# A convolution and four-layer MLP on eight cores: slots of gate weights, result sums and two loads moved

## What was changed

The gate's weights rotate through six slots in place of four; the new two lie in the last four row blocks of arrays S3 and S1, and their first loads wait until those cells are free. Result sums of row blocks 0 to 11, not 0 to 7, are made in the gate, and those of 12 to 15 in the first step of the first hidden layer; the counts that this layer waits for follow. w3's scale is loaded ahead of the ninth of the 16 tiles of w3, not behind them. The second pass's weight sums and x1 sums are made at tiles 2 and 4 of w3's second half, not 3 and 5.

```diff
--- before.py
+++ after.py
@@ -24,7 +24,7 @@
 NIC = D // 128
 NB = 16
 NSLOT = 3
-GSLOT = 4
+GSLOT = 6
 HST = NB * 4
 KPASS = NOG + 2 * HST
 
@@ -232,7 +232,8 @@
 
 
 
-    slots = [wq[i][:] for i in range(NSLOT)] + [R[:, S4, 12:16, :].rearrange("p b c -> p (b c)")]
+    slots = [wq[i][:] for i in range(NSLOT)]
+    slots += [R[:, a, 12:16, :].rearrange("p b c -> p (b c)") for a in (S4, S3, S1)]
     gs = [[gsa[:, i, :] for i in range(3)],
           [gsb[:, 0, :], gsb[:, 1, :], R[:, S7, 12:14, :].rearrange("p b c -> p (b c)")]]
     e0, e1 = ([Rf[:, a, 3, i * 512:(i + 1) * 512] for a in S6] for i in range(2))
@@ -240,7 +241,10 @@
     def slot_of(k):
 
         j = k % KPASS
-        return j % GSLOT if j < NOG else (j - NOG) % NSLOT
+        if j >= NOG:
+            return (j - NOG) % NSLOT
+        r = j // 2
+        return 2 * (r if r < 2 else (0, 2, 1)[(r - 2) % 3]) + j % 2
 
     def loaded(k):
 
@@ -502,7 +506,7 @@
                             (e[:, 2048:2560], S7), (e[:, 1536:2048], S6[p]))
                         if rr == 0:
 
-                            t.wait_ge(s_gsum, p * 10 + (4, 8, 9, 10)[q])
+                            t.wait_ge(s_gsum, p * 13 + min(4 * q + 4, 13))
                         for j, (w, a) in enumerate(products):
                             if q == 0:
 
@@ -910,7 +914,7 @@
                     gate_wsum(p, r + 1)
                 else:
                     wsum(p * 2 * HST)
-                if 0 < r <= 8:
+                if 0 < r <= 12:
                     gate_sums(p, r - 1)
                 if n == 0:
                     normal(NT - 1)
@@ -928,8 +932,8 @@
                     st = (p * 2 * NB + rr) * 4 + q
                     if st + 1 < (p + 1) * 2 * HST:
                         wsum(st + 1)
-                    if rr == 0 and q < 2:
-                        sums_of(p, slice(4 * q + 8, 4 * q + 12))
+                    if rr == 0 and q == 0:
+                        sums_of(p, slice(12, 16))
                     if rr == NB - 1 and q in (1, 2):
                         usum(p, q - 1)
                     if rr == NB and q in (0, 1):
@@ -942,12 +946,12 @@
                     m = p * 16 + dh * NTP + tl
                     if dh == 0:
                         v.wait_ge(s_res[tl], 16 * (p + 1))
-                    if p + 1 < NP and dh == 1 and tl in (3, 5):
-                        if tl == 3:
+                    if p + 1 < NP and dh == 1 and tl in (2, 4):
+                        if tl == 2:
                             for i in range(4):
                                 v.wait_ge(s_x1T[i], 16 * (p + 2))
                             gate_wsum(p + 1, 0)
-                        x1_sums(p + 1, (tl - 3) // 2)
+                        x1_sums(p + 1, (tl - 2) // 2)
                     v.wait_ge(s_pw3, m + 1)
                     z = (ta, tbb)[m % 2] if m % 16 >= 14 else (c4, c3)[m % 2]
                     v.tensor_mul(z, bank(tl), s3b[:, cols]).then_inc(s_y, 1)
@@ -1268,12 +1272,23 @@
             if k == 0:
 
                 g.wait_ge(s_lo, len(split))
-            if k == GSLOT - 1:
-
-                g.wait_ge(s_ab, NT - 1)
-            elif slot_of(k) == GSLOT - 1 and k % KPASS == GSLOT - 1:
-
-                g.wait_ge(s_out[1], 32 * (k // KPASS))
+            p, j = k // KPASS, k % KPASS
+            if j == 3:
+
+                if p == 0:
+                    g.wait_ge(s_ab, NT - 1)
+                else:
+                    g.wait_ge(s_out[1], 32 * p)
+            elif j in (6, 7):
+
+                if p > 0:
+                    g.wait_ge(s_out[j - 1], 32 * p)
+                elif j == 6:
+                    for i in range(2):
+                        g.wait_ge(s_pbst[i], 16)
+                else:
+                    for i in range(2):
+                        g.wait_ge(s_x1fst[i], 16 * ((NM - 1 - i) // NXF + 1))
             u = before(k)
             if u is not None:
 
@@ -1295,9 +1310,10 @@
             for j in range(HST):
                 load_slot(k + NOG + HST + j, h2_h[j, :, :])
             for j, (a, q) in enumerate(W3CELL):
+                if j == 8:
+                    g.dma_start(s3b[:], s3b_h).then_inc(s_s3b, 16)
                 g.wait_ge(s_step, last_step(p, q))
                 g.dma_start(R[:, a, 4 * q:4 * q + 4, :], w3_h[j, :, :].rearrange("p (b c) -> p b c", b=4)).then_inc(s_w3[j], 16)
-            g.dma_start(s3b[:], s3b_h).then_inc(s_s3b, 16)
 
     with nc.Block() as block:
         block.tensor(tensor_program)
```

## The program it belongs to

```python
# x: (4, 4096, 1024), filt: (2048,), D = 1024, HID = 4096; weights are ternary, scales per output row
x = layernorm(x + causal_conv(x, filt))            # along the sequence, by FFT
h = silu((x @ w1.T) * s1) * ((x @ w2.T) * s2)      # the gate
h = gelu((h @ h1.T) * sh1)                         # exact gelu, 4096 x 4096
h = gelu((h @ h2.T) * sh2)                         # exact gelu, 4096 x 4096
x = layernorm(x + (h @ w3.T) * s3)
```

## The kernel as it stood

| | us |
|---|---|
| time before, median of 3 runs | 2419.78 (2417.29 to 2458.66) |
| the profiled execution, its own time | 2419.37 |
| its span (slowest core) | 2417.8 |
| PE busy | 2367.3 (98%) |
| DVE busy | 1367.8 (57%) |
| ACT busy | 550.4 (23%) |

### One profiled run, no edit

The page is one execution under the profiler, slowest core; times in us unless marked ns, Lnnn a source line. Parts: engine busy times, 40 slices in busy tenths (PEclk is TensorE's granted clock), DMA queues, the critical chain, the costliest instruction groups (busy, mean ns, idle before and its releaser), DMA issues.

```text
span 2417.8 us, 30615 instructions; the slowest of 8 cores (2408.1 to 2417.8 us)
## 1 busy us (share of the span) xinstructions
PE 2367.3 (98%) x10724; PEld 1066.5 (44%) x10942; DVE 1367.8 (57%) x2129; ACT 550.4 (23%) x835; POOL 188.5 (8%) x359
## 2 busy tenths in 40 slices
PE   9999899999999999999999999999999999999998
PEld 4444334444444444444444344444444444444443
DVE  8997666644444844444417776654545754545416
ACT  5333444211111111111101445211111111111100
POOL 0000000000000000000110000000000000000100
PEclk9999999999999999999999999999999999999999
DMA  7676454455555555555694444445545444545591
GB/s 216 203 194 130 68 82 78 79 88 87 88 87 88 88 88 87 88 87 88 101 208 110 90 77 88 80 87 88 88 87 89 87 88 87 88 87 88 100 195 70
DMA packets 86597, 247.57 MB, mean 102 GB/s; under 512 B 24096, under 2 KB 24096, under 8 KB 86448
## 3 DMA queue, kind: packets, MB, share of 16 engines
q0 software_dynamic: 51008, 185.69, 45.4%
q1 hardware_dynamic: 35440, 59.91, 8.2%
HBM read 404.95 MB, written 20.97 MB: 176 GB/s over the span
## 4 chain that ended last, share of the span: by engine, by line
PE 86%; DMA 5%; DVE 4%; DVEq 2%; issue 2%; ACT 0%; SPq 0%; POOL 0%; ACTq 0%; POOLq 0%
PE pp L530 64%; PE pp L445 11%; PE pp L553 5%; PE pp L324 2%; PE pp L325 2%; PE pp L326 2%; DMA s3b_sb<-s3b 2%; DMA wq<-w 1%; DMA R<-w 1%; DMA stg<-x 1%; DVEq L954 1%; DMA x1f<-Pb 0%; DVE Rf L955 0%; DVE Rf L867 0%; DVEq L921 0%
## 5 line engine op out<-in xcount | busy, mean ns | idle before, releaser
L530 PE MATMUL pp<-R,ws 128*128 128x512 bf16 x5018 | 1139.8, 379 | 5.4
L530 PEld LDWEIGHTS pp<-R,ws 128*128 128x128 bf16 x5120 | 500.9, 98 | 604.4 <-issue 0.5
L816 DVE TENSOR_TENSOR ws<-wq 128x512 bf16<-128x512 bf16 x256 | 108.4, 424 | 674.7 <-PE pp L530 333.6
L530 PE MATMUL pp<-R,wq 128*128 128x512 bf16 x2007 | 480.0, 379 | 2.2
L530 PEld LDWEIGHTS pp<-R,wq 128*128 128x128 bf16 x2048 | 200.4, 98 | 241.6
L1151 ACT ACTIVATE tb<-pp 128x512 f32<-128x512 f32 x64 | 38.2, 598 | 1043.7 <-PE pp L530 1011.1
L1286 POOL DMA_DIRECT2D wq<-h x256 | 135.7, 530 | 1429.2 <-PE pp L530 1295.7
L1092 ACT ACTIVATE R<-tb,scl_sb 128x512 bf16<-128x512 f32 x256 | 177.4, 718 | 227.8 <-DVE tb L847 190.8
L553 PE MATMUL pp<-R 128*128 128x512 bf16 x1003 | 220.1, 379 | 1.1
L445 PE MATMUL pp<-R,wq 128*128 128x512 bf16 x752 | 178.6, 381 | 1.6 <-ACT Rf L1105 0.7
L819 DVE TENSOR_TENSOR ws<-wq 128x1024 bf16<-128x1024 bf16 x256 | 175.2, 685 | 0.0
(11 more groups left out here) (122 smaller groups left out, 1676.7 us busy)
## 6 DMA issues: line engine op xcount, KB each, us to landing
wq<-h POOLq DMA_DIRECT2D x256, 512.0 KB, 5.4
wq<-w POOLq DMA_DIRECT2D x48, 512.0 KB, 6.4
R<-w POOLq DMA_DIRECT2D x48, 512.0 KB, 17.2
stg<-x SPq DMA_DIRECT2D x22, 1024.0 KB, 7.0
Rf<-x1f SPq DMA_DIRECT2D x16, 512.0 KB, 24.5
out<-Rf SPq DMA_DIRECT2D x32, 256.0 KB, 2.2
x1b<-x1b SPq DMA_DIRECT2D x16, 256.0 KB, 6.6
x1f<-x1f SPq DMA_DIRECT2D x8, 512.0 KB, 7.4
```

The source lines that it names most:

```text
L530: mm = t.matmul(bank(7 * rr + j), w[:, b * 128:(b + 1) * 128], R[:, a, 4 * q + b, :], start=q == 0 and b == 0, stop=q == 3 and b == 3)
L816: v.tensor_add(e[:, 0:512], quad(0, 1), quad(3, 4))
```

## On the chip

Run time went down by 1.0%.

| | before | after |
|---|---|---|
| median of all runs, us | 2420.13 | 2394.94 |
| profiled execution, its own time | 2419.37 | 2393.78 |
| span of the slowest core | 2417.8 | 2392.2 |
| spans of the eight cores | 2408.1 to 2417.8 | 2389.7 to 2392.2 |

The ratio of after to before is 0.9897, 95% interval [0.988, 0.9914]: 1.0% faster, about 25 us.

What follows compares the result with a forecast made beforehand. TensorE bounds the kernel, 2367.3 of 2417.8 us busy. Some 9 us (first gate), some 4 (second), about 1 (ScalarE's copy) and about 1.5 (clock dip) total about 15 us: 2404 us, range 2394 to 2415.

Steps and rivals of the forecast that it cites:

- VectorE's wait for w3's scale is off the path: At L553 TensorE shows no wait to give back, so VectorE's 102 us of waiting there is off the path.
- 6 to 8 us for a landing: Gate's weight loads: six slots give about 12 us more, above the 6 to 8 us that a landing takes.
- Some 9 of the other 12.1 us of the first gate: First gate, TensorE's waits for VectorE's additions at L867 besides the store's: some 9 of 12.1 us come back.
- The 6.3 us wait for the store stays: First gate, at about 240 us: TensorE's 6.3 us wait follows a store's landing that VectorE waits for, and stays.
- 4 of the second gate's 6.5 us: Around and in the second gate: some 4 of TensorE's 6.5 us of waits for VectorE's additions come back.
- About 1 of the 2.3 us: Start of the second gate: about 1 of TensorE's 2.3 us wait for ScalarE's copy comes back.
- The dip at 269 us: First gate: the clock's dip to 0.84 after the wait at 269 us costs about 1.5 us and should go.
- Result sums of four more row blocks fit: In the gate: once the waits vanish, a row block has room for the 2 us of sums four more blocks get.
- The way to the slower side that the prediction named: Both gates: four more row blocks' sums delay L867's additions more than landings did, about 2430 us; slower by over 2%: 1%.

## Looking back

### Why the prediction was right, and where its terms were too small

The forecast was 2404 us, 2394 to 2415, within 2%; measured were 2394.94 us, less than 1 us inside the range, which is luck. The main mechanism was right. The gain was 25 us where 15 were forecast, because four terms of the sum were too small, and one reading, that VectorE's wait for w3's scale is off the path, was wrong.

**The main cause.** The gate's weights were loaded into a slot only once the row block two before had been read, and landed while VectorE already waited for them, 50 us in the first gate. VectorE works in order, so the addition that TensorE needs came late. Six slots load one row block (12 us) earlier. The forecast took 6 to 8 us for a landing; those on the path of the first gate took 7.9 to 9.5 us, which 12 us still cover. With the slots alone in the old kernel it took 2395.7 us (middle of the undisturbed runs), 0.75% under the kernel before on the same chip. With all parts of the change but the slots it was 0.3% slower than before. With six slots whose loads wait as long as with four it was 0.25% slower than before, and TensorE's waits of the first gate were back at 17.2 us in place of 4.2. So the lead is the main cause, not the other parts nor the place of the loads. The Trainium skill, Perfetto Trace Analysis, section Optimization Strategy, says that the same gap repeated on the engine that should be saturated can mean that there isn't room enough for the next tile; this case's traces agree, with nine waits of TensorE in the first gate and one with two more slots.

**"Some 9 of the other 12.1 us of the first gate" was too small: all 12.1 came back.** A wait of 1.2 us on TensorE stood behind 4.9 us of VectorE's waiting for weights. Once the landing no longer ends VectorE's wait, VectorE has slack in each row block (it waits for TensorE, up to 2.4 us at a time) and nothing is left of TensorE's wait. There was no reason to take three quarters.

**"The 6.3 us wait for the store stays" was wrong by 2.1 us: it fell to 4.2.** The first loads of the two new slots must wait for stores of the convolution, and the loads behind them in GpSimd's queue wait too. Before, two loads were issued while the last store was on its way (at 235.8 and 237.7 us, the store from 227.7 to 239.4); now the next one is issued at 238.2 us, when the store has landed. The store's landing fell from 11.7 to 9.4 us (on the eight cores 10.0 to 11.7, now 9.4 to 10.1). With the same hold in the old kernel, on another chip, the longest wait was 4.1 to 4.4 us on all eight cores, against 4.5 to 6.3. On a third chip it was 4.1 to 5.5 us with all parts but the slots, and so without the hold, and 4.1 to 4.5 us with the slots alone, and so with it. So the hold ends the long waits; what that is worth differs by chip. The Trainium skill, DMA: Bandwidth & Descriptors, section Issuing engines are not separate DMA queues, says that transfers started by different engines run on the same 16 DMA engines and interleave; the run with the hold agrees, as its store landed in 9.1 to 9.9 us. I had read the new waits as harmless since the cells would be free in time, and not asked what they hold back.

**"4 of the second gate's 6.5 us" was right in size:** 4.1 us (6.5 less 2.4).

**"About 1 of the 2.3 us" for ScalarE's copy at the start of the second gate was too small, and the clock behind it was left out.** The whole wait went, and with it a dip of the granted clock, which I had not looked for there. Before, in the stretch behind that wait:

```profile
1324.00:1336.00 12.00, 10.43 (x39) 4.19 (x41) 9.37 (x17) 6.67 (x12) 1.06 (x2) 0.86 0.47 126
```

After, at nearly the same place of the program (some 2.5 us earlier in it):

```profile
1303.00:1315.00 12.00, 10.70 (x49) 4.60 (x49) 7.48 (x13) 6.89 (x12) 1.98 (x4) 1.00 0.27 73
```

39 matmuls in 10.43 us of busy time against 49 in 10.70: at the later rate 10.43 us would hold 48, so 9 matmuls of 0.22 us, 2 us, were lost to the part of that stretch at 1.2 GHz. With the slots alone that dip is gone as well, though on the slowest core TensorE still waits 1.9 us for the copy; so not every such wait brings a dip. In the kernel before, the clock fell there on the three cores that waited 2.3 to 2.4 us, and not on the five that waited 1.8 us or less.

The dip at 269 us went as forecast (33 matmuls, now 51; 1.5 us). It was on four of the eight cores before and on none after; with the lead taken away it came back on three, and with all parts but the slots it was on none, so late weights don't always bring it.

**The sum as it should have been.** 12.1 + 2.1 in the first gate, 1.5 for its dip, 4.1 + 2.3 in and before the second, 2 for its dip: 24.1 of the 25.6 us between the two spans. The rest is not accounted for by name. The terms are read from one trace before and one after; the 4.3 us of the copy and its dip are this chip's slowest core's, and no run measured them as a gain (below).

**That w3's scale gives nothing back, since VectorE's wait for it is off the path, was wrong for the first of the two passes.** TensorE had no wait at L553, but the wait of 2.3 us for ScalarE's copy hangs on that scale. Before, VectorE's wait from 1200 to 1340 us, then the chain that ends in TensorE's first matmul after the copy (start, us, what):

```profile
DVE tb L953 <- DMA s3b_sb<-s3b: 52.1, 1, 52.1
...
1213.40 48.56 DMA s3b_sb<-s3b
...
1323.67 0.59 ACT pp L1105
...
1324.39 3.47 PE pp L445 x8
```

From the landing at 1262 us to the copy VectorE never waits for TensorE, on any of the eight cores: it is late all the way, and ScalarE's copy with it. After, the scale lands 16.6 us after its issue in place of 47.6, VectorE waits for the residual and for w3's products again, and the chain over this stretch is TensorE's own matmuls of w3. The x1 sums moved in the same edit and were not tried apart, so that the scale alone ends the wait is argued from the trace and not shown. Its worth in time is small and differs by chip. With the slots in, the scale and the earlier x1 sums together bring 1.7 us (2395.7 to 2394.0 us, same chip). Without the slots they bring nothing that can be measured (ratio 1.0001), though no core waits for the copy any longer.

**"Result sums of four more row blocks fit" was right with six slots only.** With six slots eight or twelve row blocks of sums make no difference (2393.1 to 2394.0 us with eight; 2393.8 to 2395.5 with twelve, but on another chip). With four slots the four more cost 0.3%, some 7 us (2418.1 to 2423.5 us with them, 2412.7 to 2415.6 without, w3's scale and x1's sums moved in both). The way to the slower side that the prediction named is thus real, at about 7 us in place of 10, and the slots take away its condition: late weights.

### What to carry to other kernels

When the saturated engine waits for an in-order helper engine, look at what that helper waits for, and count the lead of a load from the moment at which the helper asks for it, not from the matmul that uses it. Here one more slot for each of the two weight tiles of a row block made such waits vanish nearly whole, and not by three quarters, as the lead then exceeded the landing; work put on the helper was then free, while it cost some 7 us as long as the helper was late. A helper's long wait far from any wait of the saturated engine is not off the path until one has seen the helper catch up: here it was late for 60 us, up to the next stage. A new wait in a queue of loads also holds back all loads behind it, which can clear the way for a transfer that matters, or block one.

### What the runs showed of the hardware that was not expected

- The cores agree better in the changed kernel: spans of 2408.1 to 2417.8 us before, 2389.7 to 2392.2 after in the traced executions (2.5 to 4.6 us apart in its four undisturbed runs). Since the time is that of the slowest core, about 4 of the 25 us are this (the mean of the eight spans fell from 2413.1 to 2391.5 us). That it comes from taking the landings off the path is likely but not shown: the spread was 5.9 us with the slots alone and 7.4 us with the lead taken away.
- The kernel before took 2417.3 to 2420.2 us on one chip, 2411.2 to 2417.7 on the others, while all kernels with the lead of six slots lay between 2393.1 and 2395.9 on two. Why the first chip was slower was not looked into.
- A 512 KB store with two weight loads issued behind it took 10.0 to 11.7 us to land on the eight cores before, and 9.4 to 10.1 us in the changed kernel, which holds those loads back. Without the hold it was 9.0 to 10.9 us on another chip, so the ranges overlap.
